# Attention and a routed feed-forward on one core: row maxima split into bfloat16 parts ahead of their transposition, and a halved first routing block

### Which function is being tuned?

```python
xn = _layernorm(x, axis=-1)
s = attn(xn)        # scores = q k^T / sqrt(HD) + bias, causal; softmax; times v; times Wo
g = _silu(ffn(xn))  # top 2 of 8 experts by h @ router_weight.T, weights renormalised
x = x + s * g
```

### What does the change do?

The maxima are negated and split into the three parts while they still lie as 128x32 in SBUF, in five steps (a) of VectorE with other steps between some of them. One bfloat16 matmul against an identity transposes all three parts at once (T), and ScalarE copies the 96x128 result (K) to SBUF. The order of maxima and the string `UNIT` are new. In routing, loops are unrolled, the first block is cut in two halves of 512 rows, and the zero rows go out as eight plain stores of SyncE at addresses read from a register; the bias table's matmuls come after the first transpositions.

```diff
-QCAP = B * S
+QCAP = B * S + P
+        BLOCKS = [(0, 0, T // 2), (0, T // 2, T // 2)] + [(b, 0, T) for b in range(1, B)]
 # phase_a, sync
+            sp.wait_ge(pad_ready, 1)
+            for e in range(E):
+                row = nc.sync.value_load(padi[0:1, e:e + 1], min_val=0, max_val=DUMMY - P)
+                sp.dma_start(xs[bass.ds(row, P), :], zero[:]).then_inc(pad_done, 16)
 # phase_a, gpsimd
-            with pool.Fori(0, B // 2) as i:
-                for j in range(2):
-                    scatter(i * 2 + j, j)
-            for e in range(E):
-                nc.gpsimd.indirect_dma_start(
-                    xs[:, :], bass.IndirectOffsetOnAxis(ap=padi[:, e:e + 1], axis=0),
-                    zero[:], None, bounds_check=NROW - 1, oob_is_err=False).then_inc(pad_done, 16)
+            for k, (_, _, nt) in enumerate(BLOCKS):
+                pool.wait_ge(xn_ready, TILE0[k] + nt)
+                pool.wait_ge(slot_ready, k + 1)
 # phase_c
-        UNIT = ('mmmL s sm sm sB sm s sm s '
-                'sNmmt smm svm smt sm smmv spmm smx '
-                'sm sm sv smm smv sp sm smmxm '
-                'sm smv smvg sm smmxm sm svm sv '
-                'sm s s sv sTx s svv ')
+        UNIT = ('mmLm sm s sm sBN s sm smm s '
+                'smm smt smvm smp sm s smv smm '
+                's smmxt sm smvmmm sm smv spm smvm '
+                'smx smm smv sgmmv sm smx saaa sav '
+                'sa svTK s s sxv s sv ')
 # tensor
-                pe.wait_ge(mx_ready, u + 1)
-                M.transpose(bank[0:G * T, 0:P], mx[:], ident[:]).then_inc(ring_full, 1)
+                pe.wait_ge(m_step, u * 4 + 4)
+                M.matmul(bank[0:3 * G * T, 0:P], mb[:].rearrange("p n q -> p (n q)"), identb[:],
+                         start=True, stop=True).then_inc(ring_full, 1)
 # vector
-            def mT(u, bank):
-                src, mr = bank[0:G * T, 0:P], bank[0:G * T, P:2 * P]
-                V.tensor_scalar(mpart[0][:], src, -1.0, None, ALU.mult).then_inc(m_ready, 1)
...
-                V.tensor_tensor(mpart[2][:], mr, mpart[1][:], ALU.subtract).then_inc(m_ready, 1)
+            def parts(u, n):
+                if n == 0:
+                    v.wait_ge(max_done, u * NMAX + NMAX)
+                    V.tensor_reduce(mx[:], mp[:], AX.X, ALU.max).then_inc(mx_ready, 1)
+                elif n == 1:
+                    v.wait_ge(mx_ready, u + 1)
+                    V.tensor_scalar(mb[:, 0], mx[:], -1.0, None, ALU.mult).then_inc(m_step, 1)
+                elif n == 2:
+                    v.wait_ge(m_step, u * 4 + 1)
+                    V.scalar_tensor_tensor(out=mr[:], in0=mx[:], scalar=-1.0, in1=mb[:, 0], op0=ALU.mult,
+                                           op1=ALU.subtract).then_inc(m_step, 1)
+                elif n == 3:
+                    v.wait_ge(m_step, u * 4 + 2)
+                    V.tensor_copy(mb[:, 1], mr[:]).then_inc(m_step, 1)
+                else:
+                    v.wait_ge(m_step, u * 4 + 3)
+                    V.tensor_tensor(mb[:, 2], mr[:], mb[:, 1], ALU.subtract).then_inc(m_step, 1)
 # scalar
+            def copy_m(u, no, bank):
+                act.wait_ge(ring_full, no + 1)
+                if u >= 1:
+                    act.wait_ge(m_loaded, u * 48)
+                nc.scalar.copy(mst[:], bank[0:3 * G * T, 0:P]).then_inc(m_ready, 1)
 # sync, load_m
-                                 mpart[n][:]).then_inc(m_loaded, 16)
+                                 mst[n * G * T:(n + 1) * G * T, :]).then_inc(m_loaded, 16)
```

More of the change, by code:

```diff
@@ L156, in phase_a, with past_tiles @@
         CST = 16 * 7
-        def pairs(eng, body):
-            for j in range(2):
[L161 to L166, removed]
+        BLOCKS = [(0, 0, T // 2), (0, T // 2, T // 2)] + [(b, 0, T) for b in range(1, B)]
+        NBLK = len(BLOCKS)
+        TILE0 = [sum(nt for _, _, nt in BLOCKS[:k]) for k in range(NBLK)]
+        def past_tiles(k):
+            return sum(nt for _, _, nt in BLOCKS[k % 2:k:2])
         block = ctx.enter_context(nc.Block())
@@ L171, in _, with load, store @@
         def _(sp):
-            for dst, name in ((wr, "wr"), (ident, "ident"), (lowerf, "lower"),
+            def load(k):
+                b, t0, nt = BLOCKS[k]
+                rows = slice(b * S + t0 * P, b * S + (t0 + nt) * P)
+                sp.dma_start(xb[:, k % 2, 0:nt], x[rows, :].rearrange("(t p) d -> p t d", p=P)
+                             ).then_inc(x_loaded[k % 2], 16)
+            def store(k):
+                b, t0, nt = BLOCKS[k]
+                j = k % 2
+                sp.wait_ge(xT_ready, (TILE0[k] + nt) // 2)
+                sp.dma_start(xT_dram[b, :, :, t0 * P:(t0 + nt) * P], xT[:, j, :, 0:nt * P]).then_inc(xT_stored[j], 16)
+                sp.wait_ge(slot_ready, k + 1)
+                sp.dma_start(slots_dram[b].rearrange("p (c t) -> p c t", c=2)[:, :, t0:t0 + nt],
+                             slot[:, j].rearrange("p (c t) -> p c t", c=2)[:, :, 0:nt]).then_inc(slot_stored[j], 16)
+                sp.dma_start(dl_dram[b, :, t0:t0 + nt], dl[:, j, 0:nt]).then_inc(slot_stored[j], 16)
+            load(0)
+            for dst, name in ((ident, "ident"), (wr, "wr"), (lowerf, "lower"),
                               (rev, "rev"), (eoff, "eoff"), (fone, "fone")):
@@ L175, in _ @@
             sp.dma_start(rel[0:NBUCKET, :], cst["rel"]).then_inc(cst_loaded, 16)
[L177 to L193, removed]
+            load(1)
             sp.wait_ge(f_ready, 1)
@@ L200, in for_later @@
             def for_later(blk):
-                sp.dma_start(ffn["wgu"][:, bass.ds(blk, 1)], cst["wgu"][:, bass.ds(blk, 1)]).then_inc(ffn["loaded"], 16)
-                sp.dma_start(ffn["wd"][:, bass.ds(blk, 1)], cst["wd"][:, bass.ds(blk, 1)]).then_inc(ffn["loaded"], 16)
+                sp.dma_start(ffn["wgu"][:, blk:blk + 1], cst["wgu"][:, blk:blk + 1]).then_inc(ffn["loaded"], 16)
+                sp.dma_start(ffn["wd"][:, blk:blk + 1], cst["wd"][:, blk:blk + 1]).then_inc(ffn["loaded"], 16)
                 share = 2 * H // B
-                sp.dma_start(frow_dram[bass.ds(blk * share, share)],
-                             fvec_dram[bass.ds(blk * share, share), :].unsqueeze(1).to_broadcast([share, P, NREL])
+                sp.dma_start(frow_dram[blk * share:(blk + 1) * share],
+                             fvec_dram[blk * share:(blk + 1) * share, :].unsqueeze(1).to_broadcast([share, P, NREL])
                              ).then_inc(f_stored, 16)
             sp.wait_ge(f_stored, 16)
[L210 to L216, removed]
-            for j in range(2):
[L218 to L222, removed]
+            for k in range(NBLK):
+                if k + 2 < NBLK:
+                    sp.wait_ge(xn_ready, TILE0[k + 1])
+                    load(k + 2)
+                store(k)
+                if k >= 1:
+                    for_later(k - 1)
+            sp.wait_ge(pad_ready, 1)
+            for e in range(E):
+                row = nc.sync.value_load(padi[0:1, e:e + 1], min_val=0, max_val=DUMMY - P)
+                sp.dma_start(xs[bass.ds(row, P), :], zero[:]).then_inc(pad_done, 16)
+            for j in range(2):
+                sp.wait_ge(xT_stored[j], 16 * ((NBLK + 1 - j) // 2))
+                sp.wait_ge(slot_stored[j], 32 * ((NBLK + 1 - j) // 2))
             sp.wait_ge(f_stored, 16 + 16 * B)
             sp.wait_ge(dummy_done, 16 * E)
+            sp.wait_ge(pad_done, 16 * E)
         @block.gpsimd
@@ L237, in scatter @@
                 pool.sem_inc(ppassed, 1)
                 for c in range(2):
-                    for t in range(T):
+                    for t in range(nt):
                         nc.gpsimd.indirect_dma_start(
-                            xs[:, :], bass.IndirectOffsetOnAxis(ap=slot[:, j, c * T + t:c * T + t + 1], axis=0),
-                            xn[:, j, t, :], None).then_inc(scattered[j], 16)
-            with pool.Fori(0, B // 2) as i:
-                for j in range(2):
-                    scatter(i * 2 + j, j)
@@ L248, in _ @@
[L248 to L253 removed]
+                            xs[:, :], bass.IndirectOffsetOnAxis(ap=slot[:, k % 2, c * T + t:c * T + t + 1], axis=0),
+                            xn[:, k % 2, t, :], None).then_inc(scattered[k % 2], 16)
@@ L254, in _, with root @@
             for j in range(2):
-                pool.wait_ge(scattered[j], 16 * NT)
-            pool.wait_ge(pad_done, 16 * E)
+                pool.wait_ge(scattered[j], 32 * sum(nt for _, _, nt in BLOCKS[j::2]))
         @block.scalar
         def _(act):
-            def root(blk):
-                act.wait_ge(var_ready, blk + 1)
-                nc.scalar.activation(sd[:], var[:], ACT.Sqrt).then_inc(sd_ready, 1)
+            def root(k):
+                act.wait_ge(var_ready, k + 1)
+                nt = BLOCKS[k][2]
+                nc.scalar.activation(sd[:, 0:nt], var[:, 0:nt], ACT.Sqrt).then_inc(sd_ready, 1)
@@ L264, in _ @@
             root(0)
[L266 to L272, removed]
```

(161 more changed lines are left out.)

74 lines of the change are left out of this document (21 added, 53 removed).

### What does the profiler show before the change?

The page is one execution under the profiler, slowest core; times in us unless marked ns, Lnnn a source line. Parts: engine busy times, 40 slices in busy tenths (PEclk is TensorE's granted clock), DMA queues, the critical chain, the costliest instruction groups (busy, mean ns, idle before and its releaser), DMA issues.

```text
span 1929.1 us, 34416 instructions
## 1 busy us (share of the span) xinstructions
PE 1687.0 (87%) x10133; PEld 938.3 (49%) x10133; DVE 1462.9 (76%) x4709; ACT 1045.6 (54%) x2307; POOL 894.5 (46%) x886
## 2 busy tenths in 40 slices
PE   4434299999999989989999999999999998998797
PEld 3434156666675644444444444444444444443266
DVE  5655133333345699999999999999999998999766
ACT  1110033333333367767777777777777776776552
POOL 2766600000023056666666566566566566565300
PEclk9555599999999999999999999999999998999999
DMA  5766433333235235434434434434434434443389
GB/s 173 268 254 242 143 98 109 107 108 95 88 87 108 76 81 88 73 70 86 82 64 102 82 63 105 78 61 100 82 64 100 81 65 92 74 79 73 109 284 350
DMA packets 191740, 218.91 MB, mean 113 GB/s; under 512 B 60568, under 2 KB 154011, under 8 KB 189517
## 3 DMA queue, kind: packets, MB, share of 16 engines
q1 hardware_dynamic: 178892, 182.68, 40.2%
q0 software_dynamic: 12672, 34.10, 5.4%
HBM read 95.70 MB, written 76.69 MB: 89 GB/s over the span
## 4 chain that ended last, share of the span: by engine, by line
PE 61%; DVE 15%; DMA 5%; SPq 3%; issue 2%; ACT 2%; DVEq 0%
PE c_ps L1012 11%; PE c_ps L930 11%; PE c_ps L951 10%; PE c_ps L964 9%; PE c_ps L912 6%; DVE c_ps L1181 6%; PE c_ps L1030 6%; DVE c_ps L1151 4%; DMA at_qst<-c_mpart 3%; PE c_ps L1080 2%; SPq L762 2%; PE c_ps L920 2%; PE c_ps L1004 1%; PE c_ps L1022 1%; ACT at_prob L1293 1%
## 5 line engine op out<-in xcount | busy, mean ns | idle before, releaser
L1293 ACT ACTIVATE at_prob<-c_ps 128x512 f32<-128x512 f32 (+2 forms) x1248 | 655.2, 568 | 284.9 <-DVE c_ps L1181 255.3
L1181 DVE TENSOR_TENSOR c_ps<-c_ps,att_bias 128x240 f32<-128x240 f32 (+2 forms) x896 | 376.4, 439 | 43.9 <-PE c_ps L951 43.9
L1151 DVE CUSTOM_DVE_ANT_1 c_ps<-c_ps,att_biasT 128x512 f32<-128x512 f32 x600 | 404.0, 700 | 0.5 <-PE c_ps L930 0.5
L951 PE MATMUL c_ps<-at_qst,at_kst 99*128 99x512 bf16 (+3 forms) x1152 | 323.2, 335 | 48.0 <-DMA at_qst<-c_mpart 41.8
L964 PE MATMUL c_ps<-at_prob,c_vst 128*32 128x512 f32 (+3 forms) x3072 | 321.2, 497 | 4.8 <-ACT at_prob L1293 3.0
L930 PE MATMUL c_ps<-at_kst,at_qst 96*128 96x512 bf16 (+3 forms) x1152 | 308.2, 330 | 1.8 <-ACT c_rest L1276 0.8
L1012 PE MATMUL c_ps<-ffn_wgu,ffn_xT 128*128 x544 | 258.7, 598 | 3.2 <-ACT ffn_xT L1334 2.6
L1400 POOL TENSOR_TENSOR c_ra<-c_qkf,att_cos 128x512 f32<-128x512 f32 x64 | 81.5, 1274 | 377.3 <-ACT c_qkf L1267 377.1
L1207 DVE SCALAR_TENSOR_TENSOR ffn_th<-ffn_th,c_ps 128x256 f32<-128x256 f32 x136 | 57.3, 421 | 254.8 <-ACT ffn_th L1340 254.8
L1156 DVE TENSOR_REDUCE c_mp<-c_ps 128x1 f32<-128x512 f32 (+3 forms) x352 | 222.4, 632 | 0.0
L951 PEld LDWEIGHTS c_ps<-at_qst,at_kst 99*128 99x128 bf16 x1152 | 99.4, 98 | 240.7 <-ACT at_prob L1293 85.5
(11 more groups left out here) (146 smaller groups left out, 2444.6 us busy)
## 6 DMA issues: line engine op xcount, KB each, us to landing
at_qst<-c_part SPq DMA_DIRECT2D x144, 128.0 KB, 3.9
at_kst<-c_part SPq DMA_DIRECT2D x144, 128.0 KB, 4.9
ffn_x<-queue_x SPq DMA_DIRECT2D x136, 128.0 KB, 2.0
tiles_y<-ffn_y SPq DMA_DIRECT2D x136, 128.0 KB, 1.7
at_xb<-in_x SPq DMA_DIRECT2D x8, 1024.0 KB, 6.2
xT<-a_xT SPq DMA_DIRECT2D x8, 1024.0 KB, 11.9
att_xT<-xT SPq DMA_DIRECT2D x8, 1024.0 KB, 5.5
gate<-at_z SPq DMA_DIRECT2D x32, 256.0 KB
```

The source lines that it names most:

```text
L951: ins = M.matmul(st_ps[:, at:at + e - c], kst[j][0:KROWS + MROWS, h, kt * P:(kt + 1) * P], qst[j][0:KROWS + MROWS, h, kt * P + c:kt * P + ...
L1151: ins = V.tensor_tensor_reduce(out=scores, in0=scores, in1=table, scale=1.0, scalar=LOWEST, op0=ALU.add, op1=ALU.max, accum_out=out[:, h, ...
L1181: V.tensor_tensor(near, near, bias[:, j * G + h:j * G + h + per, 0:w], ALU.add).then_inc(biased, 1)
L1293: nc.scalar.activation(prob[:, at:at + per, c:e], bank(u, "piece", q)[:, 0:per * (e - c)].rearrange("p (h k) -> p h k", h=per), ACT.Exp).t ...
```

### What were the times without the change?

| what | value |
|---|---|
| time, median of 3 runs | 1932.14 us (1930.03 to 1934.01) |
| profiled execution | 1930.91 us, span 1929.1 us |
| busy share of the span | TensorE 87%, VectorE 76%, ScalarE 54%, GpSimd 46% |
| end of the routing stage | about 223 us |
| busy in 100 to 200 us | VectorE 60.69, GpSimd 70.63, TensorE 40.57 us at a granted clock of 0.52 |
| busy in 900 to 1200 us | TensorE 284.25, VectorE 291.77, ScalarE 225.19 us at a granted clock of 1.00 |
| landing of the maxima of three units in the chain of waits | 904.22, 940.12 and 975.99 us, so about 35.9 us per unit |

### What happened to the run time?

The kernel now needs 1.7% more time.

The changed kernel takes 1966.11 us (median) against 1933.08 us for the kernel before: a ratio of 1.0166, 95% interval 1.0142 to 1.019, so 32 to 33 us slower.

What follows compares the result with a forecast made beforehand. It took GpSimd's scatter issues to run nearly without a break in routing, and TensorE and VectorE to be close to full in attention's units: 1932 - 18 (routing) - 36 (attention) = 1878 us; predicted 1880 us, 1852 to 1908.

Steps and rivals of the forecast that it cites:

- four steps on a quarter of the elements per partition: At attention's unit ends, VectorE's four 0.28 us steps work on fewer elements per partition, saving perhaps 0.5 us.
- TensorE's wait for the maxima: At 31 attention unit boundaries TensorE idles 1.8 us each; 1.15 us of it comes back, 36 us in all.
- routing gives 18 us: In the routing stage, pad stores moved off GpSimd (about 10.3 us) and an earlier first scatter (8 us) together save 18 us.
- The eight pad issues: At the end of routing's GpSimd chain, pad scatters become plain SyncE stores, so about 10.3 us leave the chain.
- The 8 us of the halved first block: At routing's start, a halved first block starts the first scatter sooner, an estimated 8 us of the 34.55.
- The way named to the other side: In attention, VectorE and TensorE wait for each other's banks 1.8 us more per unit, eating 56 us: 1936 us; no chance given.

### Why was the prediction wrong: the split steps waited for GpSimd, and the removed wait was not the limit?

**Outcome and main cause.** Forecast were 1880 us (1852 to 1908); the kernel takes 1966 us, 32 to 33 us more than before. The 31 measured units of attention take 1171.0 us instead of 1128.2. The main cause is that VectorE's four steps of the split of the maxima now have all their operands in SBUF and are held until the GpSimd instruction beside them ends. The two-input step on 128x32 elements took 1.20 us in the median unit and 0.19 us where GpSimd was idle; the four steps took 2.46 us by their medians instead of 0.70. With a wait added that keeps GpSimd from running beside them, they took 0.73 us in every unit. With the same order and the same places, but the split made of seven one-input reductions of 0.18 to 0.22 us, which nothing holds up, the kernel took 1929 us: a ratio to before of 0.9971 instead of 1.0166, or 38 us less. The durations fit: by medians 2.66 us per unit (with the first reduction) fell to 1.44 us, 38 us over 31 units; summed over the 30 splits in the two traces, 76.9 us fell to 43.0 us. Of the 86 us between forecast and time, then, 38 us go with the held steps, 36 us are the wait whose removal gave nothing back, and 8 to 9 us were missing in routing; the few us left are within the intervals.

**Step: four steps on a quarter of the elements per partition save 0.5 us a unit.** This failed, with the sign reversed. The size was about right for an idle neighbour (0.70 instead of 1.11 us, so 0.4 us), and it was read from steps whose data lay in PSUM, which took 0.27 to 0.29 us in every unit. The prediction did not ask what GpSimd does at that moment. Moving the steps to SBUF cost 2.46 - 1.11 = 1.35 us per unit by medians, 42 us over 31. In the old kernel GpSimd was idle beside the first three of these steps in nearly every unit; but with the old steps out of PSUM put back into the new order, GpSimd's rotary product ran beside them in each unit but the first and the last two, and they still took 0.28 to 0.29 us.

The Trainium skill, page "SBUF — State Buffer", section "Who interferes with whom", says that GpSimd and VectorE share a pair of SBUF ports as an exclusive lock, that a VectorE instruction with two SBUF inputs contends with GpSimd's reads, and that on this chip `tensor_reduce` never does. The traces agree: 1.20 us against 0.19 us for the two-input step, and 0.20 us for the reduction beside the same kind of GpSimd instruction. That section of the Trainium skill says too that copies, casts and `tensor_scalar` can contend when they run in a two-port mode. No run here shows the mode, but the cast took 0.43 us instead of 0.16 and the `tensor_scalar` 0.37 instead of 0.18.

**Step: TensorE's wait for the maxima, 1.8 us at the end of each unit, would give back 1.15 us of it.** The wait did go (53.1 us in sum before, 1.0 us after), but this failed all the same. In its place TensorE waited 37.4 us ahead of the transposition for the held steps, and where that wait is gone too, nothing came back. With the one-input reductions, where TensorE's wait for the maxima is 0.4 us in sum and nothing is held up, the 31 units take 1131.5 us; with the routing stage alone changed, where TensorE still waits 51 us for them, they take 1131.1 us. The idle time moved. Against the run with the routing alone, TensorE's waits for ScalarE's exponentials grew from 14.6 to 33.8 us and its waits for VectorE's maxima from none listed to 9.8 us, and it was busy 17.4 us longer with nearly the same matmuls (1076.0 instead of 1058.6 us). VectorE was busy 11.1 us less (1046.9 instead of 1058.0) and waited 78 us for TensorE instead of 66. The prediction said that both engines were close to full, and still took 36 us from TensorE's side alone. VectorE's own waits for TensorE, 63 us in the same units before, would have had to shrink with it, and they did not. Which part of the new order makes these other waits was not taken apart.

**Step: routing gives 18 us.** Half right: the kernel got 9.5 us of it. GpSimd's first instruction after routing came 11.6 us sooner, and the kernel before with the new routing stage alone was 0.49% faster (interval 0.21 to 0.76%), 9.5 us. The eight pad issues, 10.3 us at the end of GpSimd's chain, left it as said. The 8 us of the halved first block did not last: the first scatter came 8.0 us sooner (26.52 instead of 34.55), then GpSimd paused for 3.3 and 6.5 us ahead of the next two blocks, and the third block's scatters began at 56.37 us against 56.06 us for the second block before, the same rows of x. The last scatter came 0.8 us sooner.

**The way named to the other side** was that the two engines would wait for each other's banks, at 1936 us. The direction was right, but that mechanism is not what made this kernel slow: with the steps no longer held, the new order ran at 0.9971 of the time before, and the old order with the new split at 0.9988. A cost of the new order does show with the old split: put into the new order, it took 1944 us (1.0033), against 1926 us (0.9951) in the old order, both with the new routing. VectorE there waited 19.9 us in sum for the transposition of the maxima; that this is the reason was not tried. So the two parts of the change are not simply additive.

### What carries over to other kernels?

Before moving a short VectorE step from PSUM to SBUF, look at what GpSimd runs at that moment: here a step of 0.19 us took 1.20 us, the rest of GpSimd's instruction, and the minimum beside the median shows it. Where two engines are nearly full and feed each other, a removed wait of one is worth only what shortens the whole unit: here 51 us of TensorE's waits went, and the units took 1131.5 us instead of 1131.1. A head start at the front of a pipeline is worth what is left of it at the last item, not at the first: here 8.0 us at the first scatter and 0.8 us at the last.

### What did the runs show of the hardware that was not expected?

A VectorE instruction with two SBUF inputs of 32 elements per partition ended 0.04 to 0.05 us after the end of the GpSimd instruction beside it, in all 31 units that had one: it took 1203 ns in the median and 1211 at most beside a `tensor_tensor`, 191 ns alone. Steps with an input in PSUM and at most one in SBUF (277 to 288 ns beside GpSimd's rotary product) and one-input reductions in SBUF (0.18 to 0.22 us) were not stretched. Holding GpSimd back so that nothing overlapped gave the short steps too, but made the kernel 80 us slower than the change, though GpSimd is busy in only 690 of 1171 us.
